# A two-layer graph network on one core: layer norms on centred rows, one root per half, z rows on ScalarE

## The chip, the cores and the metric

The kernel runs on 1 core of one Trainium2 chip. The metric is the time of one execution on the device in microseconds (us), lower is better. All data is float32. TensorE (PE) multiplies, with its weight loads shown as PEld; VectorE is DVE, ScalarE ACT, GpSimd POOL and SyncE SP.

## The reference

There are 50,000 nodes with 96 channels, 50,000 edges sorted by destination, and 4 edge attributes. The output is what remains after two residual blocks, each closed by a layer norm over the 96 channels:

```python
def _layernorm(x, axis=-1, eps=1e-05):
    m = jnp.mean(x, axis=axis, keepdims=True)
    v = jnp.var(x, axis=axis, keepdims=True)
    return (x - m) / jnp.sqrt(v + eps)
...
x = _layernorm(x + _L0_gnn_ref(x, edge_index, edge_attr_4, ...), axis=-1)
x = _layernorm(x + _L1_gnn_ref(x, edge_index, W1, b1, W2, b2, prelu_a), axis=-1)
```

The first block takes a message per edge (a matrix product over both end nodes and the edge features, ReLU, normalization over all edges), sums the messages per destination node and adds a node feature made in the same way. The second block is two graph convolutions. In each, a row h becomes h @ W, is scaled by deg^-1/2 at both ends of an edge, summed over the edges into a node and the node's own loop, gets a bias and goes through `where(x > 0, x, a * x)`. `deg` is a node's number of incoming edges plus one.

## The kernel before

The nodes are padded and cut into 98 halves of 512, each of four tiles of 128. A group is two halves. Four stages follow each other; each is a block in which every engine runs its own instruction list and meets the others at semaphores.

**Messages** (lines 123 to 803) gathers end nodes, makes the messages, stores them as `rows` in DRAM and works out the statistics over all edges. Out of them comes `comb`, a matrix of 98 x 193: 96 columns that give the row x + block, 96 that give the same row centred and times W1, and one that gives the degree. `comb` is the product of `shifts` and `ident_w1` (line 737); `ident_w1` holds an identity in its left half and the centred W1 in its right (lines 269, 368).

**Residual layer** (`first_layer`). For each half SP loads four windows of edge rows (L935) and the columns of x (L940). VectorE makes 0/1 masks of which edge goes to which node (`hots`, L980). TensorE sums the edges by products with these masks (L1063) and makes the node features (L1071). VectorE joins the sums, x and the features into y (L988, L993). TensorE multiplies y by comb (`products`, L1080), which puts per tile the row, the z row and the degree into PSUM. The layer norm follows: VectorE takes statistics and aggregates of the row (L1023, L1032), ScalarE takes the root of variance + eps (L1104) and two roots of degrees (L1107), VectorE makes two reciprocals, two scales and a lift (`scales_of`, L1003 to L1011), and ScalarE writes the x rows with scale and lift (L1116) and the z rows of tiles 0 and 1 (L1119); VectorE writes the z rows of tiles 2 and 3 (`high_z`, L1015). GpSimd stores both.

Both are scaled with the degree at once: x rows are kept times deg^1/2, z rows times deg^-1/2. The order is written out by hand, three halves deep. In step i VectorE does `hots(i+1)`, `sums_and_x(i)`, `scales_of(i-2)`, `add_own(i)`, `high_z(i-2)`, `statistics(i-1)` and `moments(i-1)`. ScalarE does `own_features(i)`, `rows_out(i-2)`, `square_roots(i-1)`. TensorE does `sum_edges(i)`, `own_features(i)`, `products(i-1)`. Most tiles have two buffers, windows and x columns three; the products of a half go into the PSUM banks of the half two before, so they wait until its x and z rows are read.

**First convolution** (`conv_layer`, layer 1). GpSimd gathers the z rows of the edges' source nodes (L1185), SP stores them as edge rows and loads windows of them (L1217); masks on VectorE (L1262) and three products a tile (L1349 to L1351) sum them; slopes on VectorE, a product with W2, and Copies with scale on ScalarE (L1404) give the next z rows. Ahead of the loop, the roots of the degrees are transposed on TensorE and written out.

**Second convolution** (layer 2). The same up to the sums. ScalarE makes the positive and the negative part (L1413, L1414), TensorE turns them back into rows (L1370 with an identity, L1371 with the slopes, `minus`), VectorE adds the stored x rows (`add_x`, L1280) and does the statistics (L1288, L1297, L1299), ScalarE the root (L1418), VectorE reciprocal and lift (L1306, L1308), ScalarE the output rows (L1426). In step i VectorE does `hots(i+1)`, `scales_of(i-2)`, `add_x(i-1)`, `statistics(i-1)`, `moments(i-1)`. SP issues the windows of a half when the sums three halves before are done, and then its x rows (L1222) when the y of three halves before is out (L1221).

Of the kernel before, what the change touches and what calls it, by code (L numbers as in the profile page):

```python
# [6 lines left out]
C = 96  # L7
# [49 lines left out]
def build_program(nc, n, a, out):  # L57
# [17 lines left out]
    with ExitStack() as ctx:  # L75
# [47 lines left out]
        with ExitStack() as c1:  # L123
# [129 lines left out]
            def _(dve):  # L253
# [552 lines left out]
        with ExitStack() as c3:  # L806
            z_res = c3.enter_context(nc.sbuf_tensor("z_res", [P, chunks, C], F32))
            with ExitStack() as c2:
                first_layer(nc, maker(c2, "l0_"), *semaphores(c2, "l0_"), c2, groups, chunks, a, rows, area, z_tab[0], x1_tab, bank,
                            iota_f, part_f, lo_i, flag_i, w_node, comb, msx, nsc, z_res, sqs, dinv)  # L810
# [67 lines left out]
def first_layer(nc, sb, sem, pair, ctx, groups, chunks, a, rows, area, z_tab, x1_tab, bank, iota_f, part_f,  # L878
                lo_i, flag_i, w_node, comb, msx, nsc, z_res, sqs, dinv):
# [13 lines left out]
    inv = sb("inv", [P, 2, HALF])  # L893
    to_x = sb("to_x", [P, 2, HALF])
    to_z = sb("to_z", [P, 2, HALF])
    lift = sb("lift", [P, 2, HALF])
    eps = sb("eps", [P, 1])
# [9 lines left out]
    ln_set, mv_set, roots, deg_root, rstd_set, dinv_set, scales, lifted = (  # L907
        sem(k) for k in ("ln_set", "mv_set", "roots", "deg_root", "rstd_set", "dinv_set", "scales", "lifted"))
    x_set, z_low, z_high, z_out, consts = (sem(k) for k in ("x_set", "z_low", "z_high", "z_out", "consts"))
# [52 lines left out]
    def _(dve):  # L962
        V = nc.vector
        V.memset(eps[:], EPS).then_inc(consts, 1)
# [30 lines left out]
        def scales_of(h):  # L995
# [15 lines left out]
            V.scalar_tensor_tensor(lift[:, s], mv[:, s, :, 0], -1.0, to_x[:, s], ALU.mult, ALU.mult).then_inc(lifted, 1)  # L1011

        def high_z(h):
            for u in (2, 3):
                V.tensor_scalar(z_res[:, h * HALF + u, :], of_tile(h, u)[:, C:2 * C], to_z[:, h % 2, u:u + 1], None, ALU.mult).then_inc(z_high, 1)  # L1015

        def statistics(h):
            s = h % 2
            dve.wait_ge(rows_set, h + 1)
            if h >= 2:  # L1020
                dve.wait_ge(mv_set, HALF * (h - 1))
            for u in range(HALF):
                V.bn_stats(ln[:, s, u], of_tile(h, u)[:, 0:C]).then_inc(ln_set, 1)  # L1023

        def moments(h):
            s = h % 2
            if h >= 2:
                dve.wait_ge(lifted, h - 1)
                dve.wait_ge(roots, h - 1)
            for u in range(HALF):  # L1030
                dve.wait_ge(ln_set, HALF * h + u + 1)
                V.bn_aggr(mv[:, s, u, :], ln[:, s, u, :]).then_inc(mv_set, 1)  # L1032

        hots(0)
        for i in range(halves + 2):
# [8 lines left out]
            if i >= 2:  # L1044
                high_z(i - 2)
            if 1 <= i <= halves:
                statistics(i - 1)
                moments(i - 1)

    @block.tensor  # L1050
    def _(pe):
# [21 lines left out]
        def products(h):  # L1073
            pe.wait_ge(y_set, h + 1)
            if h >= 2:
                pe.wait_ge(x_set, HALF * (h - 1))
                pe.wait_ge(z_low, 2 * (h - 1))
                pe.wait_ge(z_high, 2 * (h - 1))
# [13 lines left out]
    def _(act):  # L1092
# [5 lines left out]

        def square_roots(h):
# [402 lines left out]
```

## Time and profile before

| | us |
|---|---|
| median of 3 runs | 2377.06 (2358.79 to 2405.14) |
| the profiled execution | 2363.99 |
| its span, first to last instruction | 2362.2 |
| PE busy | 2010.7 (85%) |
| DVE busy | 1591.4 (67%) |
| ACT busy | 907.2 (38%) |
| POOL busy | 1367.1 (58%) |

The stages follow one another in time: messages to about 795 us, the residual layer to 1236, the first convolution to about 1780, the second to the end. The shares above are averages over all of them. A timeline row gives the start, the duration and the form; a duration runs from issue to the last result, so rows of one engine overlap, and the time that an instruction holds its engine is the distance to the next start.

### The profile page before, as it was taken

To read this page: it belongs to the slowest core of one execution; us is meant where nothing else is said; L and a number is where in the kernel's file an instruction comes from. 1 tells how busy PE (TensorE), PEld (TensorE's weight loads), DVE (VectorE), ACT (ScalarE), POOL (GpSimd) and SP (SyncE) were. 2 spreads that over 40 slices of the span, in tenths; PEclk is the share of its full clock that TensorE was granted. 3 is DMA by queue.
4 is the path that set the end of the run, shared out by engine and by line. 5 is a ranking of instruction groups with operands and counts; after the bars stand their busy time and mean duration, and the time that the engine had idled before them with its cause. 6 is when DMAs were issued, how large, how long until landed. Compare 5 with 4: busy or idle time off the path is not lost. (4 is left out here: it accounts for less than half of the span.)

```text
span 2362.2 us, 52716 instructions
## 1 busy us (share of the span) xinstructions
PE 2010.7 (85%) x14240; PEld 1769.1 (75%) x14240; DVE 1591.4 (67%) x6424; ACT 907.2 (38%) x2552; POOL 1367.1 (58%) x1485
## 2 busy tenths in 40 slices
PE   8799999999996599999973887888881988989887
PEld 4578887777785477777762887888881988888887
DVE  8745566566667799999982665656661666666666
ACT  6423233332332266666650221212120545545545
POOL 6777677776610033333337777777736777767660
PEclk9988799999998699999995888889885999999988
DMA  2356576666653377777754777777754888998885
GB/s 62 97 132 153 134 172 154 157 158 156 156 136 87 101 204 204 206 204 204 205 162 101 179 181 177 181 178 179 176 139 97 202 207 199 207 196 198 199 196 129
DMA packets 565711, 387.80 MB, mean 164 GB/s; under 512 B 363473, under 2 KB 511081, under 8 KB 565438
## 3 DMA queue, kind: packets, MB, share of 16 engines
q1 hardware_dynamic: 355340, 224.37, 36.7%
q0 software_dynamic: 53440, 101.51, 18.2%
q10 hardware_dynamic: 156658, 58.70, 10.9%
q8 instruction: 120, 1.97, 0.3%
q14 instruction: 153, 1.25, 0.2%
HBM read 248.79 MB, written 135.55 MB: 163 GB/s over the span
## 5 line engine op out<-in xcount | busy, mean ns | idle before, releaser
L1185 POOL DMA_INDIRECT l_g_rows<-z,ends_i x784 | 747.0, 953 | 315.1 <-issue 231.9
L1349 PE MATMUL bank<-ident,z_res 128*96 128x128 f32 x1568 | 341.3, 302 | 214.8 <-DVE l_hot L1262 214.5
L1262 DVE TENSOR_SCALAR l_hot<-iota_i,l_win 96x128 f32<-96x128 int32 x1568 | 333.5, 297 | 282.0 <-DMA l_win<-rows 280.6
L585 POOL DMA_INDIRECT msg<-in_x,ends_i x392 | 371.7, 948 | 124.7 <-issue 119.2
L1349 PEld LDWEIGHTS bank<-ident,z_res 128*96 128x96 f32 x1568 | 237.5, 183 | 227.2 <-DVE l_hot L1262 144.3
L1350 PE MATMUL bank<-l_hot,l_win 97*96 97x128 f32 x1568 | 334.8, 298 | 0.0
L1351 PE MATMUL bank<-l_hot,l_win 96*96 96x128 f32 x1568 | 334.3, 298 | 0.0
L949 POOL DMA_DIRECT2D x<-l_x_rows x98 | 73.6, 751 | 371.5 <-ACT l_x_rows L1116 371.5
L1404 ACT ACTIVATE z_res<-bank,dinv 128x96 f32<-128x96 f32 x392 | 101.3, 341 | 438.4 <-PE bank L1360 413.6
L1351 PEld LDWEIGHTS bank<-l_hot,l_win 96*96 96x96 f32 x1568 | 244.5, 184 | 0.0
L1350 PEld LDWEIGHTS bank<-l_hot,l_win 97*96 97x96 f32 x1568 | 244.5, 184 | 0.0
L393 DVE COPY g_cols<-bank 96x512 f32<-96x512 f32 x98 | 67.3, 687 | 244.2 <-PE bank L696 228.8
L1080 PEld LDWEIGHTS bank<-comb,l_y 98*128 98x128 f32 x784 | 125.5, 189 | 102.4 <-issue 102.4
L1063 PE MATMUL bank<-l_hot,l_win 96*97 96x128 f32 x1568 | 190.1, 275 | 13.7 <-DVE l_hot L980 13.7
L1063 PEld LDWEIGHTS bank<-l_hot,l_win 96*97 96x97 f32 x1568 | 184.2, 166 | 15.8 <-issue 15.4
L1426 ACT ACTIVATE l_o_rows<-l_y,l_lift,l_inv 128x96 f32<-128x96 f32 x392 | 150.7, 456 | 90.3 <-DVE l_lift L1308 89.7
L756 ACT ACTIVATE msg<-bank 128x384 f32 (+1 forms) x98 | 48.2, 492 | 352.8 <-PE bank L657 352.8
L383 DVE TENSOR_SCALAR hot_x<-dst_i,dinv,node_w 96x128 f32<-96x128 int32 x588 | 160.6, 355 | 16.7 <-DMA dst_i<-in_dst_row 13.4
L1080 PE MATMUL bank<-comb,l_y 98*128 98x193 f32 x784 | 151.2, 336 | 23.4 <-issue 20.2
L696 PE MATMUL bank<-hot_x,x_win 96*96 96x128 f32 x1176 | 161.9, 293 | 7.1 <-DMA x_win<-in_x 7.1
L655 PE MATMUL bank<-w_src,g_cols 96*128 96x96 f32 x784 | 158.9, 285 | 7.1 <-issue 7.1
L598 POOL DMA_INDIRECT g_dst<-in_x,ends_i x98 | 94.9, 969 | 112.5 <-PE bank L696 88.3
(213 smaller groups left out, 4128.0 us busy)
## 6 DMA issues: line engine op xcount, KB each, us to landing
l_win<-rows SPq DMA_DIRECT2D x1176, 73.5 KB, 1.9
rows<-l_g_rows SPq DMA_DIRECT2D x98, 384.0 KB, 5.7
x_win<-in_x SPq DMA_DIRECT2D x294, 72.0 KB
rows<-msg ACTq DMA_DIRECT2D x49, 392.0 KB
xc<-in_xT SPq DMA_DIRECT2D x98, 192.0 KB
l_xc<-in_xT SPq DMA_DIRECT2D x98, 192.0 KB, 2.8
x<-l_x_rows POOLq DMA_DIRECT2D x98, 192.0 KB, 3.0
z<-z_res POOLq DMA_DIRECT2D x98, 192.0 KB, 3.5
```

The costliest lines, as they stand in the source:

```text
L383: V.tensor_scalar(hot_x[0:XP, w, u * P:(u + 1) * P], dst_i[:, u * P:(u + 1) * P], firsts[0:XP, bass.ds(at + u, 1)], node_w[0:XP, w:w + 1], ...
L585: nc.gpsimd.indirect_dma_start(msg[:, c, 0:C], None, a["x"], bass.IndirectOffsetOnAxis(ends_i[:, 0, c:c + 1], axis=0)).then_inc(gathered[g ...
L655: T.matmul(o, g_cols[:, 0, e], w_src[:], start=True, stop=False)
L696: last = T.matmul(ps_d[0:C, u * P:(u + 1) * P], x_win[:, q, u, w, :], hot_x[0:XP, w, u * P:(u + 1) * P], start=(w == 0), stop=(w == XW - 1))
L1063: last = T.matmul(ps_a[h % 2][0:C + 1, u * P:(u + 1) * P], win[:, h % WS, u, w, 0:C + 1], hot[0:XP, h % 2, u * XW + w, :], start=(w == 0), ...
L1080: last = T.matmul(of_tile(h, u), y[:, h % 2, u * P:(u + 1) * P], comb[:], start=True, stop=True)
L1185: nc.gpsimd.indirect_dma_start(g_rows[:, g % GS, u, :], None, z_of, bass.IndirectOffsetOnAxis(ends_i[:, 0, c:c + 1], axis=0)).then_inc(gat ...
L1262: V.tensor_scalar(hot[0:XP, h % 2, u * XW + w, :], iota_i[0:XP, :], float((h * HALF + u) * P), win[0:XP, s, u, w, DST:DST + 1], ALU.add, A ...
L1349: T.matmul(to, z_res[:, h * HALF + u, :], ident[:], start=True, stop=False)
L1350: T.matmul(to, win[0:C + 1, h % WS, u, 0, 0:C], hot[0:C + 1, s, u * XW, :], start=False, stop=False)
L1351: last = T.matmul(to, win[0:XP, h % WS, u, 1, 0:C], hot[0:XP, s, u * XW + 1, :], start=False, stop=True)
L1426: nc.scalar.activation(o_rows[:, h % OS, u], y[:, s, u], ACT.Identity, bias=lift[:, s, u:u + 1], scale=inv[:, s, u:u + 1]).then_inc(o_set, 1)
```

## The change

The left half of `ident_w1` becomes the centring matrix, identity minus 1/96, so the rows that `products` gives have mean zero, and no lift is needed. In the residual layer the degree is copied as it is, and the root is taken of (variance + eps) x degree, which gives the scale of the z rows by one reciprocal; that times the degree is the scale of the x rows. The variances of tiles 0 to 2 still come from VectorE's statistics; that of tile 3 comes from a Square with an accumulator output on ScalarE (`last_variance`). All z rows are written by ScalarE. In the second convolution `plus` and `minus` contain the centring, the variances are four products of y with itself that add up along the row, and the lift is gone. x1 is kept centred. Since `sqs` now holds degrees, a root of all of them stands ahead of the first convolution, and `dinv` becomes their reciprocal there.

```diff
-                step(V.tensor_copy(ident_w1[:, 0:C], ident[0:C, 0:C]))
...
+                step(V.tensor_copy(ident_w1[:, 0:C], centre[:]))
...
@@ first_layer, pool
-            pool.wait_ge(z_low, 2 * (h + 1))
-            pool.wait_ge(z_high, 2 * (h + 1))
+            pool.wait_ge(z_set, HALF * (h + 1))
...
@@ first_layer, vector
-                dve.wait_ge(z_low, 2 * (h - 1))
-                dve.wait_ge(z_high, 2 * (h - 1))
-            V.reciprocal(inv[:, s], dev[:, s]).then_inc(rstd_set, 1)
-            dve.wait_ge(deg_root, 2 * h + 2)
-            V.reciprocal(dinv[:, four], sqs[:, four]).then_inc(dinv_set, 1)
-            dve.wait_ge(rstd_set, h + 1)
-            V.tensor_tensor(to_x[:, s], inv[:, s], sqs[:, four], ALU.mult).then_inc(scales, 1)
-            dve.wait_ge(dinv_set, h + 1)
-            V.tensor_tensor(to_z[:, s], inv[:, s], dinv[:, four], ALU.mult).then_inc(scales, 1)
-            dve.wait_ge(scales, 2 * h + 2)
-            V.scalar_tensor_tensor(lift[:, s], mv[:, s, :, 0], -1.0, to_x[:, s], ALU.mult, ALU.mult).then_inc(lifted, 1)
-
-        def high_z(h):
...
+                dve.wait_ge(z_set, HALF * (h - 1))
+            V.reciprocal(to_z[:, s], dev[:, s]).then_inc(to_z_set, 1)
+            dve.wait_ge(to_z_set, h + 1)
+            V.tensor_tensor(to_x[:, s], to_z[:, s], sqs[:, four], ALU.mult).then_inc(to_x_set, 1)
+
+        def variances(h):
             s = h % 2
             dve.wait_ge(rows_set, h + 1)
             if h >= 2:
...
+                dve.wait_ge(mv_set, (HALF - 1) * (h - 1))
+                dve.wait_ge(var_deg, h - 1)
+            for u in (2, 0, 1):
                 V.bn_stats(ln[:, s, u], of_tile(h, u)[:, 0:C]).then_inc(ln_set, 1)
...
+            for i, u in enumerate((2, 0, 1)):
+                dve.wait_ge(ln_set, (HALF - 1) * h + i + 1)
                 V.bn_aggr(mv[:, s, u, :], ln[:, s, u, :]).then_inc(mv_set, 1)
+            dve.wait_ge(mv_set, (HALF - 1) * (h + 1))
+            dve.wait_ge(own_var, h + 1)
+            dve.wait_ge(degs, 2 * h + 2)
+            if h >= 2:
+                dve.wait_ge(to_z_set, h - 1)
+            V.scalar_tensor_tensor(dev[:, s], mv[:, s, :, 1], EPS, sqs[:, h * HALF:(h + 1) * HALF], ALU.add, ALU.mult).then_inc(var_deg, 1)
...
             if i < halves:
                 add_own(i)
-            if i >= 2:
-                high_z(i - 2)
             if 1 <= i <= halves:
-                statistics(i - 1)
-                moments(i - 1)
+                variances(i - 1)
...
@@ first_layer, scalar
+        def last_variance(h):
+            s = h % 2
+            act.wait_ge(ln_set, (HALF - 1) * h + 1)
+            if h >= 2:
+                act.wait_ge(var_deg, h - 1)
+            if h:
+                act.wait_ge(own_var, h)
+            nc.scalar.activation(squares[:], of_tile(h, HALF - 1)[:, 0:C], ACT.Square, scale=C ** -0.5, accum_out=mv[:, s, HALF - 1, 1:2]).then_inc(own_var, 1)
+            for j in (1, 0):
+                if j == 0:
+                    act.wait_ge(ln_set, (HALF - 1) * (h + 1))
+                both = ps_r[s][j][:, 0:2 * wide_c].rearrange("p (t c) -> p t c", t=2)
+                nc.scalar.activation(sqs[:, h * HALF + 2 * j:h * HALF + 2 * j + 2], both[:, :, 2 * C], ACT.Copy).then_inc(degs, 1)
+
         def square_roots(h):
...
+            act.wait_ge(var_deg, h + 1)
+            nc.scalar.activation(dev[:, h % 2], dev[:, h % 2], ACT.Sqrt).then_inc(roots, 1)
 
         def rows_out(h):
             s = h % 2
-            act.wait_ge(lifted, h + 1)
+            act.wait_ge(to_x_set, h + 1)
...
+            for u in range(HALF):
+                nc.scalar.activation(z_res[:, h * HALF + u, :], of_tile(h, u)[:, C:2 * C], ACT.Copy, scale=to_z[:, s, u:u + 1]).then_inc(z_set, 1)
+                nc.scalar.activation(x_rows[:, h % OS, u], of_tile(h, u)[:, 0:C], ACT.Copy, scale=to_x[:, s, u:u + 1]).then_inc(x_set, 1)
...
             if i >= 2:
                 rows_out(i - 2)
             if 1 <= i <= halves:
+                last_variance(i - 1)
                 square_roots(i - 1)
...
@@ conv_layer, vector
-            V.tensor_tensor(dinv[:], dinv[:], dinv[:], ALU.mult).then_inc(consts, 1)
+            V.reciprocal(dinv[:], sqs[:]).then_inc(consts, 1)
...
+            V.tensor_scalar(plus[:], ident[0:C, 0:C], 1.0 / C, None, ALU.subtract).then_inc(consts, 1)
...
+            V.tensor_scalar(minus[:], plus[:], slope[:, 0:1], -1.0, ALU.mult, ALU.mult).then_inc(consts, 1)
...
-                V.bn_stats(ln[:, s, u], y[:, s, u]).then_inc(ln_set, 1)
...
+                if h or u >= 2:
+                    dve.wait_ge(var_set, HALF * h + u - 1)
+                V.scalar_tensor_tensor(squares[:, u % 2], y[:, s, u], 1.0 / C, y[:, s, u], ALU.mult, ALU.mult, accum_out=var[:, s, u:u + 1]).then_inc(var_set, 1)
+            dve.wait_ge(var_set, HALF * (h + 1))
+            if h >= 2:
+                dve.wait_ge(rstd_set, h - 1)
+            V.tensor_tensor(dev[:, s], var[:, s], sqs[:, h * HALF:(h + 1) * HALF], ALU.add).then_inc(shifted, 1)
...
-            dve.wait_ge(rstd_set, h + 1)
-            V.scalar_tensor_tensor(lift[:, s], mv[:, s, :, 0], -1.0, inv[:, s], ALU.mult, ALU.mult).then_inc(lifted, 1)
...
@@ conv_layer, tensor and scalar
-                T.matmul(to, part[:, s, 0, u * P:(u + 1) * P], ident[0:C, 0:C], start=True, stop=False)
+                T.matmul(to, part[:, s, 0, u * P:(u + 1) * P], plus[:], start=True, stop=False)
...
+            nc.scalar.activation(root[:], sqs[:], ACT.Sqrt).then_inc(rooted, 1)
...
-                nc.scalar.activation(o_rows[:, h % OS, u], y[:, s, u], ACT.Identity, bias=lift[:, s, u:u + 1], scale=inv[:, s, u:u + 1]).then_inc(o_set, 1)
+                nc.scalar.activation(o_rows[:, h % OS, u], y[:, s, u], ACT.Copy, scale=inv[:, s, u:u + 1]).then_inc(o_set, 1)
```

## Rows read from the trace of the kernel before

**Rows 1.** Windows: length; PE, PEld, DVE, ACT, POOL; granted clock; DMA share; GB/s.

```profile
795.00:1226.00 431.00, 407.73 (x2538) 327.54 (x2539) 422.00 (x1730) 265.20 (x956) 140.47 (x189) 0.99 0.69 200
900.00:1150.00 250.00, 236.63 (x1482) 189.68 (x1482) 247.76 (x1025) 157.40 (x571) 85.08 (x114) 1.00 0.71 205
1780.00:2362.00 582.00, 477.24 (x3920) 471.11 (x3920) 358.09 (x1963) 273.14 (x686) 372.45 (x392) 0.89 0.81 185
```

**Rows 2.** Timeline of VectorE, residual layer, one period: start us, us, instruction, [idle before].

```profile
1000.96 1.19 DVE L980 SCALAR_TENSOR_TENSOR l_hot<-l_win,l_numbers 96x1024 f32<-96x1024 f32 x1
1002.07 0.74 DVE L988 SCALAR_TENSOR_TENSOR l_y<-bank,msx,l_xc 97x512 f32<-97x512 f32 x1
1002.73 0.16 DVE L1003 RECIPROCAL l_inv<-l_dev 128x4 f32<-128x4 f32 x1
...
1002.93 0.16 DVE L1007 TENSOR_TENSOR l_to_x<-l_inv,sqs 128x4 f32<-128x4 f32 x1
...
1003.20 0.16 DVE L1011 SCALAR_TENSOR_TENSOR l_lift<-l_mv,l_to_x 128x4 f32<-128x4 f32 x1
1003.28 0.75 DVE L993 SCALAR_TENSOR_TENSOR l_y<-l_own,nsc,l_y 96x512 f32<-96x512 f32 x1
1003.95 0.53 DVE L1015 TENSOR_SCALAR z_res<-bank,l_to_z 128x96 f32<-128x96 f32 x2
1004.40 0.74 DVE L1023 BATCH_NORM_STATS2 l_ln<-bank 128x6 f32<-128x96 f32 x4
1005.07 0.36 DVE L1032 BATCH_NORM_AGGREGATE l_mv<-l_ln 128x2 f32<-128x6 f32 x4
1005.34 1.19 DVE L980 SCALAR_TENSOR_TENSOR l_hot<-l_win,l_numbers 96x1024 f32<-96x1024 f32 x1
```

**Rows 3.** Timeline of ScalarE in the same period.

```profile
1003.39 0.34 ACT L1119 ACTIVATE z_res<-bank,l_to_z 128x96 f32<-128x96 f32 x1 [1.43 <-DVE l_lift L1011]
1003.63 0.42 ACT L1116 ACTIVATE l_x_rows<-bank,l_lift,l_to_x 128x96 f32<-128x96 f32 x1
...
1004.17 1.10 ACT L1116 ACTIVATE l_x_rows<-bank,l_lift,l_to_x 128x96 f32<-128x96 f32 x3
1005.46 0.30 ACT L1104 ACTIVATE l_dev<-l_mv,l_eps 128x4 f32<-128x4 f32 x1 [0.19 <-DVE l_mv L1032]
1005.66 0.21 ACT L1107 ACTIVATE sqs<-bank 128x2 f32<-128x2 f32 x2
```

**Rows 4.** Timeline of TensorE in the same period.

```profile
1004.11 1.03 PE L1071 MATMUL bank<-l_xc,w_node 97*96 97x512 f32 x2
1005.37 1.55 PE L1080 MATMUL bank<-comb,l_y 98*128 98x193 f32 x8 [0.23 <-issue]
1006.75 1.91 PE L1063 MATMUL bank<-l_hot,l_win 96*97 96x128 f32 x16
```

**Rows 5.** Timeline of ScalarE, first convolution, four Copies with scale.

```profile
1503.78 1.03 ACT L1404 ACTIVATE z_res<-bank,dinv 128x96 f32<-128x96 f32 x4 [2.48 <-PE bank L1360]
```

**Rows 6.** Timeline of ScalarE, second convolution, two long instructions in a row.

```profile
2001.32 0.59 ACT L1413 ACTIVATE l_part<-bank 96x512 f32<-96x512 f32 x1 [0.52 <-PE bank L1351]
...
2001.82 0.58 ACT L1414 ACTIVATE l_part<-bank 96x512 f32<-96x512 f32 x1
```

**Rows 7.** Timeline of VectorE, second convolution, one half.

```profile
2002.84 1.65 DVE L1262 TENSOR_SCALAR l_hot<-iota_i,l_win 96x128 f32<-96x128 int32 x8 [2.37 <-DMA l_win<-rows]
2004.42 0.17 DVE L1306 RECIPROCAL l_inv<-l_dev 128x4 f32<-128x4 f32 x1
...
2004.73 0.56 DVE L1280 TENSOR_TENSOR l_y<-bank,l_x_rows 128x384 f32<-128x384 f32 x1
...
2006.45 1.71 DVE L1262 TENSOR_SCALAR l_hot<-iota_i,l_win 96x128 f32<-96x128 int32 x8
```

**Rows 8.** What SP's queue waited for, 1850 to 2300 us: total, times, longest.

```profile
SPq L1222 <- DVE l_y L1280: 157.6, 76, 4.6
```

**Rows 9.** Groups of ScalarE instructions, whole trace: busy us, mean ns, idle before.

```profile
L749 ACT ACT_TABLE_LOAD x1 | 1.3, 1283 | 0.0
```

More of the change, by code:

```diff
@@ L892, in first_layer @@
     dev = sb("dev", [P, 2, HALF])
-    inv = sb("inv", [P, 2, HALF])
     to_x = sb("to_x", [P, 2, HALF])
     to_z = sb("to_z", [P, 2, HALF])
-    lift = sb("lift", [P, 2, HALF])
-    eps = sb("eps", [P, 1])
+    squares = sb("squares", [P, C])
     x_rows = sb("x_rows", [P, OS, HALF, C])
@@ L906, in first_layer @@
         sem(k) for k in ("hot_set", "summed", "own_ps", "own_relu", "y1", "y_set", "rows_set"))
-    ln_set, mv_set, roots, deg_root, rstd_set, dinv_set, scales, lifted = (
-        sem(k) for k in ("ln_set", "mv_set", "roots", "deg_root", "rstd_set", "dinv_set", "scales", "lifted"))
-    x_set, z_low, z_high, z_out, consts = (sem(k) for k in ("x_set", "z_low", "z_high", "z_out", "consts"))
+    ln_set, mv_set, own_var, degs, var_deg, roots, to_z_set, to_x_set = (
+        sem(k) for k in ("ln_set", "mv_set", "own_var", "degs", "var_deg", "roots", "to_z_set", "to_x_set"))
+    x_set, z_set, z_out, consts = (sem(k) for k in ("x_set", "z_set", "z_out", "consts"))
     big_in, big_hot, big_sum, big_acc, big_zero, big_key, big_out = (
@@ L963, in _ @@
         V = nc.vector
-        V.memset(eps[:], EPS).then_inc(consts, 1)
+        V.memset(squares[:], 0.0).then_inc(consts, 1)
         V.memset(xc[C:C + 1], 1.0).then_inc(consts, 1)
@@ L1076, in products @@
                 pe.wait_ge(x_set, HALF * (h - 1))
-                pe.wait_ge(z_low, 2 * (h - 1))
-                pe.wait_ge(z_high, 2 * (h - 1))
+                pe.wait_ge(z_set, HALF * (h - 1))
+                pe.wait_ge(ln_set, (HALF - 1) * (h - 1))
+                pe.wait_ge(own_var, h - 1)
             for u in range(HALF):
@@ L1109, in rows_out @@
+        def square_roots(h):
+            act.wait_ge(var_deg, h + 1)
+            nc.scalar.activation(dev[:, h % 2], dev[:, h % 2], ACT.Sqrt).then_inc(roots, 1)
         def rows_out(h):
             s = h % 2
-            act.wait_ge(lifted, h + 1)
+            act.wait_ge(to_x_set, h + 1)
             if h >= OS:
                 act.wait_ge(x_out[h % OS], 16 * (h // OS))
-            def x_row(u):
-                nc.scalar.activation(x_rows[:, h % OS, u], of_tile(h, u)[:, 0:C], ACT.Identity,
-                                     bias=lift[:, s, u:u + 1], scale=to_x[:, s, u:u + 1]).then_inc(x_set, 1)
@@ L1149, in conv_layer @@
         o_rows = sb("o_rows", [P, OS, HALF, C])
+        plus = sb("plus", [C, C])
         minus = sb("minus", [C, C])
-        ln = sb("ln", [P, 2, HALF, 6])
-        mv = sb("mv", [P, 2, HALF, 2])
+        squares = sb("squares", [P, 2, C])
+        var = sb("var", [P, 2, HALF])
         dev = sb("dev", [P, 2, HALF])
         inv = sb("inv", [P, 2, HALF])
-        lift = sb("lift", [P, 2, HALF])
     sums = sb("sums", [P, R])
@@ L1174, in conv_layer @@
     blocks = [(b, min(P, chunks - b * P)) for b in range(-(-chunks // P))]
-    sq_cols = sb("sq_cols", [P, len(blocks), P]) if layer == 1 else None
+    if layer == 1:
+        sq_cols = sb("sq_cols", [P, len(blocks), P])
+        root = sb("root", [P, chunks])
     block = ctx.enter_context(nc.Block())
@@ L1280, in add_x, with variances @@
             V.tensor_tensor(y[:, s].rearrange("p t c -> p (t c)"), ps_z[s][:, 0:HALF * C], x_rows[:, h % XS].rearrange("p t c -> p (t c)"), ALU.add).then_inc(y_set, 1)
-        def statistics(h):
+        def variances(h):
             s = h % 2
@@ L1321, in _ @@
                 add_x(i - 1)
-                statistics(i - 1)
-                moments(i - 1)
+                variances(i - 1)
     @block.tensor
@@ L1332, in _ @@
                     pe.wait_ge(sq_set, b - 1)
-                T.transpose(bank[4 + b % 2][0:tiles, 0:P], sqs[:, b * P:b * P + tiles], ident[:]).then_inc(sq_ps, 1)
+                T.transpose(bank[4 + b % 2][0:tiles, 0:P], root[:, b * P:b * P + tiles], ident[:]).then_inc(sq_ps, 1)
             pe.wait_ge(sq_set, len(blocks))
@@ L1387, in _ @@
     def _(act):
+        if layer == 1:
+            nc.scalar.activation(root[:], sqs[:], ACT.Sqrt).then_inc(rooted, 1)
         flag = act.value_load(flag_i[0:1, 0:1], min_val=0, max_val=1)
```

59 lines of the change are left out of this document (13 added, 46 removed).

## The prediction

> **What bounds the kernel now.** I read the busy time by stage first, because a mean over the whole program mixes stages with different limits. The diff leaves alone the stage that makes the messages, apart from one constant, and the loop of the first convolution. It changes the loop of the residual layer (795 to 1226 us) and that of the second convolution (1780 to 2362 us). In the middle of the first, VectorE is busy for 247.8 of 250 us, TensorE for 236.6, ScalarE for 157.4 [rows 1]: VectorE sets the pace, TensorE is 5% behind it, ScalarE has a third of its time free. In the second nobody is full: TensorE 477 of 582 us, VectorE 358, and the DMA engines' share is 0.81.
>
> Then I took the timeline of VectorE over one period. The mask instruction L980 starts at 1000.96 and again at 1005.34: 4.38 us for one half of 512 nodes, and everything between starts as soon as the one ahead lets it [rows 2]. ScalarE starts its rows once L1011 has made the lift, and is idle 1.43 us before them [rows 3]. The statistics on VectorE wait for nobody: before the change no VectorE instruction of a period needs what ScalarE does in the same period, but for a square root that has long been taken. Hence its 99%.
>
> **The change, residual layer, engine by engine.** Per half VectorE loses two z rows (0.45 us from L1015 to L1023), one of four BN statistics and one of four aggregates (0.67 / 4 and 0.27 / 4, so 0.23), and the second reciprocal, one product and the lift; it gains one small product of variance and degree. By start-to-start times it then has 1.11 (mask) + 0.66 (y) + 0.20 (reciprocal, and the product that waits for it) + 0.08 + 0.67 (own part) + 0.50 + 0.20 (three statistics, three aggregates) + 0.16 (the last result must be out) + 0.08 = 3.66 us, 0.72 less than now [rows 2]. Were VectorE's load all, TensorE would take over at 0.947 x 4.38 = 4.15 us [rows 1].
>
> ScalarE gets two more z rows and a Square with an accumulator output. The x rows lose their bias: an Identity with bias and scale takes 0.42 us, a Copy with scale 0.34 [rows 3]. Four such Copies in the first convolution take 1.03 us, so one starts every (1.03 - 0.34) / 3 = 0.23 us [rows 5]. Eight cost 7 x 0.23 + 0.34 = 1.95 us; the six of now take from 1003.39 to 1005.27, 1.88 us. With own part 0.50, Square 0.30, degrees 0.21 and root 0.20 ScalarE stays near 3.1 us a half: not its load, its place counts.
>
> **The new wait.** The small product in variances() (dev from mv and sqs) waits for own_var and degs, and ScalarE gives those for half i-1 only after rows_out(i-2), which waits for the scales of half i-2, which VectorE makes in this same period after mask and y. Queued behind that waiting product on VectorE are the next mask, and with it TensorE's next edge sums, the next y and the next scales. So one period is now a closed chain VectorE to ScalarE to VectorE. From the start of that product:
> - to the start of the next mask, as L1011 to L993: 0.08
> - mask 1.11, y 0.66, reciprocal until its product starts 0.20 [rows 2]
> - that product and the hand-over to ScalarE, as L1011 at 1003.20 to L1119 at 1003.39: 0.19 [rows 2, 3]
> - eight rows at 0.23: 1.84 [rows 5]
> - Square with constant scale until the next may start: 512 columns take 0.50 from L1413 to L1414, and a column costs (0.59 - 0.16) / 510 = 0.85 ns, so 0.50 - 416 x 0.00085 = 0.15 [rows 3, 6]
> - writing out the accumulator: no row shows it. At least 0; at most a whole small ACTIVATE that nothing overlaps, 0.30 as L1104. I take 0.15, one ACTIVATE as short as L1107 [rows 3]
> - the two Copies of the degrees, as the two of L1107: 0.21; hand-over to VectorE 0.04 [rows 3]
>
> Sum 4.63 us against 4.38. The root of the product (0.2 us) hides under the mask; it would cost its 0.2 if the mask were shorter than 0.4. VectorE's own work ahead of the product is done after 2.13 + 0.67 + 0.70 + 0.16 = 3.66, so the statistics are no longer what is late, and VectorE should stand idle 0.97 us in each period. TensorE's products of the next half wait for the same rows as now and have 0.5 us to spare. Lower end: accumulator 0, 4.48. Upper end: accumulator 0.30, Square not overlapped (+0.09), rows at 0.24 (+0.08): 4.95. Over 97 periods that is **+24 us**, between +10 and +55.
>
> Here a rule of the skill meets the rows. A z row costs 0.45 / 2 = 0.23 us on VectorE and 0.23 us on ScalarE [rows 2, 5], so moving two is even in engine time and costs 0.46 us on the chain; left where they were, the chain would be 4.17, below 4.38. The Trainium skill ("ScalarE: Activation LUTs", Rules for kernel authors) says to multiply on VectorE and not on ScalarE. It argues by speed, which these rows do not show for float32 out of PSUM; by its speed the move would lose more than the even trade.
>
> **The change, second convolution.** Its period is set by a ring: VectorE's masks after the windows land (L1262, 2002.84), reciprocal and lift (2004.42), y (2004.73), and when y is out SP may load x rows and the windows behind them. SP's queue waits for that y for 157.6 us, in 76 of 82 halves [rows 7, 8]. That ring spans two halves. The change takes the lift and its wait out: 0.31 becomes 0.09, so 0.22 for two halves, at most 0.22 x 49 = -11 us. The DMA engines are at 0.81 of the stage [rows 1], so transfers asked for earlier will partly land no earlier: I take **-5**, about half. The variances: four statistics, four aggregates and the sum take from 2005.29 to 2006.45, 1.16 us. Now each of four squares with two SBUF inputs: 512 columns hold VectorE 0.67 us (L993), a column costs (0.75 - 0.16) / 508 = 1.16 ns, so 0.67 - 0.48 = 0.19 each, 0.76, plus 0.2 for the last result and the sum, plus four accumulator outputs of 0 to 0.16: 0.96 to 1.60 [rows 2, 7]. The cover is VectorE's wait for windows ahead of the masks, 2.37 us in the half shown [rows 7]; in halves whose windows are there already it would delay the masks. If the cover is gone in one half of two, 0.4 x 49 = +20. The rows show no penalty for two SBUF inputs: L993 has them and takes what L988, with one in PSUM, takes (0.75, 0.74) [rows 2]. The Trainium skill ("Vector Engine (DVE) Microarchitecture Reference", Points that are easy to get wrong) says that this very form with two inputs wider than bf16 runs at half throughput. By that rule the squares would cost 4 x 0.11 = 0.44 us more a half and my -5 would be about 0.
>
> ScalarE's output rows lose a bias too; it idles before its parts. TensorE keeps count and shapes, with other constants. Off the loops: a root over 392 columns ahead of the first convolution, a reciprocal in place of a product, two small constants; 392 columns at 0.85 to 1.16 ns, under 1 us together, beside the gathers that must all land before the first window. I take nothing; without that cover, 1 us.
>
> **Sum:** profiled execution 2364.0 us (span 2362.2) + 24 - 5 = 2383. The median of three runs is 13 above the profiled one (2377), which would make 2396; I name 2390, between them. It is slower than before by 0.8%, inside the 2% that a measurement of this kernel can tell from no change.
>
> **Rivals.**
> 1. Slower by over 2%. The accumulator output empties ScalarE's pipeline ahead of and behind it. Place: between the last x row and the product of variance and degree. From 4.87 us a period (0.49 x 97 = 47 us) it decides; with the upper end 4.95 and no help from the second convolution: 2364 + 55 + 0 = 2419, by the median 2432. For it: nothing in the trace bounds that output well. Against: ScalarE's small instructions overlap now (two in 0.21 us). TensorE's idle time grows by 0.5 us a period; its granted clock was 1.00 with 0.23 us of idle [rows 1, 4], and 0.89 in the second convolution where it waits longer. That would come on top. Chance 0.20.
> 2. Faster. Rows and tail on ScalarE take at most 2.1 us instead of 2.35 (a row every 0.195 us), so the ring is no longer than now and TensorE sets 4.15: -0.23 x 97 = -22, and the full -11 behind: 2331, by the median 2344. For it: VectorE really has 0.72 us less. Against: four Copies in a row at 0.23, measured. Chance 0.15.
> 3. The change does not do what it says: Square needs another table than Sqrt, then two loads of 1.28 us a half, +250 us, 2614. After the load at L749 Relu, Identity, Copy and Sqrt go on in turn with no other [rows 9]. Chance 0.02.
>
> Forecast 0.63. Range: the forecast's own ends are 2364 + 10 - 11 = 2363 and 2377 + 55 = 2432; I reach down to 2350, halfway into rival 2, and up to 2432, the end of rival 1. Faster by over 2% needs -47 us, more than rival 2 has, 0.07; slower by over 2% rivals 1 and 3, 0.22; within 0.71.
>
> **What would show it.** In the residual layer: period 4.63; VectorE idle about 1 us before the small product, released by ScalarE's Copies of the degrees; the Square 0.23 us behind the last x row; ScalarE idle before its first z row still above 0.5 us; VectorE busy near 80%. In the second convolution: y 0.09 us behind the reciprocal, stage shorter by 5 us. Wrong if VectorE has no idle time there, if the small product waits for its own aggregates, or if TensorE's edge sums are the ones waited for.

## The result, and the profile after

The changed kernel takes 2402.7 us, the kernel before 2377.7 (medians of 20 runs each). The ratio of undisturbed runs, which leaves the slow executions out and so is not the quotient of the medians, is 1.017, with a 95% interval from 1.013 to 1.021. It is slower; whether by more than 2% the interval leaves open. Its size depends on the measure: the medians are 25 us apart, the ratio would make it 41. I had named 2390 and "slower by 0.8%".

The profiled execution has a span of 2402.6 us, 40.4 more than that of before. I cut both by the first and last start of instructions that both have:

| stretch | before | after | difference |
|---|---|---|---|
| start to first mask of the residual layer (messages) | 795.2 | 811.9 | +16.7 |
| residual layer, first to last mask (97 periods) | 425.4 | 467.0 | +41.6 |
| last mask there to first of the first convolution | 59.7 | 60.8 | +1.1 |
| first convolution, first mask to last z row | 493.1 | 489.9 | -3.2 |
| to the first y of the second convolution | 56.4 | 57.0 | +0.6 |
| second convolution, first to last y | 522.5 | 507.1 | -15.4 |
| tail | 9.9 | 8.9 | -1.0 |

The first line is spread, not the change: in the profiled executions of the twelve experiments that line ran from 780.8 to 830.6 us with practically the same code ahead of it. So the change is +42 in the residual layer and -15 in the second convolution; their sum, +27, is close to the 25 between the medians. The two are not equally firm. The residual layer takes 466.7 to 468.0 us in seven executions that leave it as changed, and 425.4 and 425.0 in two of the kernel before. The second convolution's level differs from chip to chip, and the record does not say whether these two profiled executions ran on one chip; its -15 is taken up again in (6).

The view of one source line, here of the mask in the residual layer (shortest, median and longest ns, first and last start) and of the y in the second convolution:

```profile
L977 DVE SCALAR_TENSOR_TENSOR l_hot<-l_win,l_numbers x98: 1211/1222/1223, 811.9 to 1278.9; 96x1024 f32<-96x1024 f32 x98
```

```profile
L1271 DVE TENSOR_TENSOR l_y<-bank,l_x_rows x98: 517/557/558, 1886.6 to 2393.7; 128x384 f32<-128x384 f32 x98
```

Now the middle of the residual layer, in the windows view, beside that of before [rows 1]:

```profile
900.00:1150.00 250.00, 226.37 (x1341) 168.81 (x1342) 187.69 (x617) 154.38 (x720) 77.60 (x104) 1.00 0.66 185
```

VectorE's busy time fell from 247.8 to 187.7 us of 250, and it did not get faster for it: TensorE's fell too, from 236.6 to 226.4. The granted clock is 1.00 in both, the full 2.4 GHz, and ScalarE is about as busy as before. No engine is full any more. The waits view of the same stretch says what took the place (engine, line, whom it waited for: total us, times, longest):

```profile
ACT z_res L1108 <- DVE l_to_x L1001: 72.9, 51, 1.8
DVE l_dev L1019 <- ACT sqs L1096: 61.0, 52, 1.5
...
PEld bank L1047 <- DVE l_hot L977: 32.1, 52, 1.0
```

ScalarE and VectorE wait for each other, 51 and 52 times: ScalarE's first z row for the scales (L1001), VectorE's product of variance and degree (L1019) for the Copies of the degrees (L1096). That is a ring. One period of it, VectorE's timeline against [rows 2]:

```profile
1099.25 1.22 DVE L977 SCALAR_TENSOR_TENSOR l_hot<-l_win,l_numbers 96x1024 f32<-96x1024 f32 x1
1100.39 0.74 DVE L985 SCALAR_TENSOR_TENSOR l_y<-bank,msx,l_xc 97x512 f32<-97x512 f32 x1
1101.05 0.16 DVE L999 RECIPROCAL l_to_z<-l_dev 128x4 f32<-128x4 f32 x1
1101.25 0.16 DVE L1001 TENSOR_TENSOR l_to_x<-l_to_z,sqs 128x4 f32<-128x4 f32 x1
1101.34 0.75 DVE L990 SCALAR_TENSOR_TENSOR l_y<-l_own,nsc,l_y 96x512 f32<-96x512 f32 x1
1102.01 0.58 DVE L1010 BATCH_NORM_STATS2 l_ln<-bank 128x6 f32<-128x96 f32 x3
1102.51 0.29 DVE L1013 BATCH_NORM_AGGREGATE l_mv<-l_ln 128x2 f32<-128x6 f32 x3
1103.97 0.16 DVE L1019 SCALAR_TENSOR_TENSOR l_dev<-l_mv,sqs 128x4 f32<-128x4 f32 x1 [1.17 <-ACT sqs L1096]
1104.09 1.22 DVE L977 SCALAR_TENSOR_TENSOR l_hot<-l_win,l_numbers 96x1024 f32<-96x1024 f32 x1
```

The mask L977 starts at 1099.25 and at 1104.09, 4.84 us later (4.81 is the mean over the stage). Behind the three aggregates VectorE stands still for 1.17 us. ScalarE in the same period, against [rows 3]:

```profile
1101.45 0.34 ACT L1108 ACTIVATE z_res<-bank,l_to_z 128x96 f32<-128x96 f32 x1 [1.43 <-DVE l_to_x L1001]
1101.68 0.33 ACT L1109 ACTIVATE l_x_rows<-bank,l_to_x 128x96 f32<-128x96 f32 x1
...
1103.03 0.38 ACT L1109 ACTIVATE l_x_rows<-bank,l_to_x 128x96 f32<-128x96 f32 x1
1103.25 0.30 ACT L1091 ACTIVATE l_squares<-bank 128x96 f32<-128x96 f32 x1
1103.38 0.26 ACT L1091 ACTIVATION_READ_ACCUMULATOR l_squares<-bank 128x1 f32 x1
1103.47 0.29 ACT L1096 ACTIVATE sqs<-bank 128x2 f32<-128x2 f32 x2
1104.17 0.21 ACT L1100 ACTIVATE l_dev<-l_dev 128x4 f32<-128x4 f32 x1 [0.40 <-DVE l_dev L1019]
```

Eight rows without a bias, then the Square, the instruction that writes out its accumulator, and the two Copies. And TensorE, which waits 0.31 us for each mask:

```profile
1100.52 1.99 PE L1047 MATMUL bank<-l_hot,l_win 96*97 96x128 f32 x16 [0.31 <-DVE l_hot L977]
1102.35 1.02 PE L1055 MATMUL bank<-l_xc,w_node 97*96 97x512 f32 x2
1103.51 1.55 PE L1065 MATMUL bank<-comb,l_y 98*128 98x193 f32 x8
```

VectorE's timeline in the second convolution: y now starts right behind the reciprocal (before, 0.31 us behind it [rows 7]), and the squares, each with its accumulator read, start 0.18 us apart from the second on:

```profile
2100.78 1.72 DVE L1253 TENSOR_SCALAR l_hot<-iota_i,l_win 96x128 f32<-96x128 int32 x8 [2.43 <-DMA l_win<-rows]
2102.42 0.16 DVE L1292 RECIPROCAL l_inv<-l_dev 128x4 f32<-128x4 f32 x1
2102.51 0.52 DVE L1271 TENSOR_TENSOR l_y<-bank,l_x_rows 128x384 f32<-128x384 f32 x1
2103.06 0.33 DVE L1281 SCALAR_TENSOR_TENSOR l_squares<-l_y 128x96 f32<-128x96 f32 x1
2103.32 0.08 DVE L1281 DVE_READ_ACCUMULATOR l_squares<-l_y 128x1 f32 x1
2103.32 0.25 DVE L1281 SCALAR_TENSOR_TENSOR l_squares<-l_y 128x96 f32<-128x96 f32 x1
...
2103.50 0.25 DVE L1281 SCALAR_TENSOR_TENSOR l_squares<-l_y 128x96 f32<-128x96 f32 x1
...
2103.97 0.16 DVE L1285 TENSOR_TENSOR l_dev<-l_var,sqs 128x4 f32<-128x4 f32 x1
2104.05 1.65 DVE L1253 TENSOR_SCALAR l_hot<-iota_i,l_win 96x128 f32<-96x128 int32 x8
```

### The profile page after: what moved, and what is told of

The parts are those of the page before. It is cut to its first block and busy times, and to the rows that moved or that the text cites. A ratio compares the mean times of both kernels' runs of the same rounds, so it can differ in the third digit from the quotient of the medians.

```text
span 2402.6 us, 52327 instructions
## 1 busy us (share of the span) xinstructions
PE 2035.1 (85%) x14240; PEld 1762.4 (73%) x14240; DVE 1486.3 (62%) x5739; ACT 893.6 (37%) x2945; POOL 1367.6 (57%) x1485
## 5 line engine op out<-in xcount | busy, mean ns | idle before, releaser
L1335 PE MATMUL bank<-l_hot,l_win 96*96 96x128 f32 x1568 | 328.9, 294 | 0.0
L1047 PE MATMUL bank<-l_hot,l_win 96*97 96x128 f32 x1568 | 196.3, 279 | 43.4 <-DVE l_hot L977 43.4
L1047 PEld LDWEIGHTS bank<-l_hot,l_win 96*97 96x97 f32 x1568 | 175.8, 165 | 72.3 <-DVE l_hot L977 57.2
L1108 ACT ACTIVATE z_res<-bank,l_to_z 128x96 f32<-128x96 f32 x392 | 138.8, 354 | 135.5 <-DVE l_to_x L1001 135.4
```

The lines of the kernel that those rows point to most:

```text
L1047: last = T.matmul(ps_a[h % 2][0:C + 1, u * P:(u + 1) * P], win[:, h % WS, u, w, 0:C + 1], hot[0:XP, h % 2, u * XW + w, :], start=(w == 0), ...
L1108: nc.scalar.activation(z_res[:, h * HALF + u, :], of_tile(h, u)[:, C:2 * C], ACT.Copy, scale=to_z[:, s, u:u + 1]).then_inc(z_set, 1)
L1335: last = T.matmul(to, win[0:XP, h % WS, u, 1, 0:C], hot[0:XP, s, u * XW + 1, :], start=False, stop=True)
```

## The experiments

All are against the changed kernel; a ratio is to the kernel before, run beside it. "Residual layer" and "second convolution" are the stretches of the table above. The twelve ran in three groups of four, each group on a chip of its own: the first group is 1 to 4, the second 5, 6 and the first runs of 7 and 8, the third the second runs of 7 and 8, then 9 and 10. Stretches of the second convolution are compared inside a group only. The residual layer's period is the same on every chip: 4.81 to 4.83 in all seven executions that leave it as changed. A stage is read from the one profiled execution of each kernel; the kernels of 6 to 9 ran only that once, so no ratio is given for them.

**1. The changed kernel once more.**

> The changed kernel once more, to see how far its stages move from one execution to the next. My theory: in the residual layer one half takes 4.81 to 4.84 us whatever the execution, because a closed chain of engine times sets it; the message stage, whose code is the same as before, ended 17 us later in the profiled run only by the spread of that stage, and moves by 5 to 20 us between executions. Rival: the message stage is really slower in the changed kernel, so its end lies again near 812 us and not near 795.

Measured: ratio 1.012 [1.001, 1.023], residual layer 467.2 us (4.816 a half), messages to 830.6. The residual layer repeats to 0.2 us here. The message stretch moved by another 19 us with the same code, and the kernel before, once more (6), needed 822.6 for it instead of 795.2. Kernels with the changed message code also needed only 798.9 (5) and 780.8 (7, first run): the rival falls.

**2. The small product behind the next mask.** The same instruction with the same four waits, issued one mask later:

```diff
                 V.bn_aggr(mv[:, s, u, :], ln[:, s, u, :]).then_inc(mv_set, 1)
+
+        def variance_by_degree(h):
+            s = h % 2
             dve.wait_ge(mv_set, (HALF - 1) * (h + 1))
...
             if i + 1 < halves:
                 hots(i + 1)
+            if i >= 2:
+                variance_by_degree(i - 2)
             if i < halves:
                 sums_and_x(i)
```

> The product of variance and degree moves on VectorE from behind the variances to behind the next mask. Nothing else changes. My theory: the closed chain loses the mask (1.14 us of 4.84), so it is 3.70, VectorE's own work is 3.7 to 3.8 with no wait, and TensorE sets the period at 4.15 to 4.25. The residual layer is 55 to 65 us shorter than in the changed kernel, the whole about 2340 to 2350, 25 to 40 us under the kernel before. Rival: the stage is held by ScalarE's load or by PSUM banks that come free late; then the period stays above 4.6 and the time above 2385.

Measured: 2347.9 us, ratio 0.977 [0.967, 0.987]; residual layer 379.9 us, 3.916 a half, 87 us less than as changed and 45 less than before. Nothing was taken off any engine, so the loss was not load but the place of one wait. The stage gained more than I expected, because TensorE's floor is lower than I had put it. Its timeline shows it without a gap, 3.91 us from one block of edge sums to the next:

```profile
1100.27 1.91 PE L1052 MATMUL bank<-l_hot,l_win 96*97 96x128 f32 x16
1102.01 1.02 PE L1060 MATMUL bank<-l_xc,w_node 97*96 97x512 f32 x2
1102.88 1.47 PE L1070 MATMUL bank<-comb,l_y 98*128 98x193 f32 x8
1104.18 1.91 PE L1052 MATMUL bank<-l_hot,l_win 96*97 96x128 f32 x16
```

VectorE's product is there between mask and y, with no idle time in front, and what VectorE waits for now is the own part, 0.28 us for ScalarE's L1087, which comes behind TensorE's node features. First VectorE's timeline, then ScalarE's row:

```profile
1101.19 1.21 DVE L977 SCALAR_TENSOR_TENSOR l_hot<-l_win,l_numbers 96x1024 f32<-96x1024 f32 x1
1102.33 0.15 DVE L1022 SCALAR_TENSOR_TENSOR l_dev<-l_mv,sqs 128x4 f32<-128x4 f32 x1
1102.40 0.74 DVE L985 SCALAR_TENSOR_TENSOR l_y<-bank,msx,l_xc 97x512 f32<-97x512 f32 x1
...
1103.70 0.75 DVE L990 SCALAR_TENSOR_TENSOR l_y<-l_own,nsc,l_y 96x512 f32<-96x512 f32 x1 [0.28 <-ACT l_own L1087]
```

```profile
1103.07 0.59 ACT L1087 ACTIVATE l_own<-bank 96x512 f32<-96x512 f32 x1 [0.36 <-PE bank L1060]
```

**3. Two z rows back on VectorE**, as `high_z` of the kernel before, behind the own part; ScalarE's x rows of tiles 2 and 3 wait for them again, as before.

```diff
+            for u in (2, 3):
+                V.tensor_scalar(z_res[:, h * HALF + u, :], of_tile(h, u)[:, C:2 * C], to_z[:, h % 2, u:u + 1], None, ALU.mult).then_inc(z_high, 1)
...
+                if u == 2:
+                    act.wait_ge(z_high, 2 * (h + 1))
```

> The z rows of tiles 2 and 3 go back to VectorE; everything else as in the changed kernel. My theory: the chain is 2 x 0.23 us shorter, 4.38 us, while VectorE's own load rises from 3.7 to 4.15: period 4.38 to 4.42, residual layer 40 us shorter than in the changed kernel, whole about 2360, near the kernel before. Rival, engine load decides: VectorE gets 0.45 us more work, so the period does not fall, or rises.

Measured: ratio 1.002 [0.996, 1.007]; residual layer 441.8, 4.555 a half: 25 us shorter than as changed, though VectorE has 0.45 us more to do in each period and ScalarE less. That refutes the rival of engine load. But it is 0.26 us a half, not 0.46. The rest is in ScalarE's timeline: its x rows of tiles 2 and 3 wait for VectorE's z rows, which come behind the own part. First VectorE's timeline, then ScalarE's:

```profile
1100.48 0.53 DVE L1007 TENSOR_SCALAR z_res<-bank,l_to_z 128x96 f32<-128x96 f32 x2
```

```profile
1100.60 1.02 ACT L1121 ACTIVATE l_x_rows<-bank,l_to_x 128x96 f32<-128x96 f32 x3
1101.51 0.25 ACT L1100 ACTIVATE l_squares<-bank 128x96 f32<-128x96 f32 x1
```

The z rows start at 1100.48 and take 0.53 us, and the three x rows, two of which need them, take 1.02 us where 0.23 between starts would make it 0.80. The ring then runs over VectorE's own part instead of ScalarE's two z rows; I had left this out.

**4. The wait for the degrees last.**

```diff
             dve.wait_ge(mv_set, (HALF - 1) * (h + 1))
-            dve.wait_ge(own_var, h + 1)
-            dve.wait_ge(degs, 2 * h + 2)
             if h >= 2:
                 dve.wait_ge(to_z_set, h - 1)
+            dve.wait_ge(own_var, h + 1)
+            dve.wait_ge(degs, 2 * h + 2)
```

> Ahead of the product of variance and degree the four waits are put in another order, so that the wait for the degrees is the last. From the end of the last Copy of the degrees to the product the changed kernel takes 0.21 us, where I had set 0.04. Theory A: the wait instruction that stands behind the one for the degrees costs it; the gap becomes 0.15 or less, period 4.78 or less, 6 us or more less in all. Theory B: the gap is the way of ScalarE's small result; nothing changes: gap 0.21, period 4.84.

Measured: ratio 1.012 [1.003, 1.021]; residual layer 460.7, 4.749 a half, 6.5 us less in the stage, and a gap of 0.15 us where it was 0.21, from the end of the Copies at 1105.43 + 0.29 to the product at 1105.87:

```profile
1105.43 0.29 ACT L1096 ACTIVATE sqs<-bank 128x2 f32<-128x2 f32 x2
```

```profile
1105.87 0.16 DVE L1019 SCALAR_TENSOR_TENSOR l_dev<-l_mv,sqs 128x4 f32<-128x4 f32 x1 [1.09 <-ACT sqs L1096]
```

The stage, which is 466.7 to 468.0 us in all executions with the old order, decides for theory A by its own numbers; the whole time is too coarse for 6 us. Taking the one wait whose semaphore has long been reached out from behind the open ones saved 0.06 to 0.07 us a half on this path. It is not a price that such a wait has everywhere. In experiment 2 VectorE's own part also has one behind its open wait (for `y1`, reached at 1102.40 + 0.74 = 1103.14), and it starts at 1103.70, 0.04 us after ScalarE's L1087 has ended at 1103.07 + 0.59. Why it cost something here and nothing visible there is open.

**5. No Square.** Four statistics and four aggregates on VectorE, no accumulator output on ScalarE:

```diff
-            for u in (2, 0, 1):
+            for u in (2, 3, 0, 1):
                 V.bn_stats(ln[:, s, u], of_tile(h, u)[:, 0:C]).then_inc(ln_set, 1)
...
-            nc.scalar.activation(squares[:], of_tile(h, HALF - 1)[:, 0:C], ACT.Square, scale=C ** -0.5, accum_out=mv[:, s, HALF - 1, 1:2]).then_inc(own_var, 1)
```

> The fourth variance of the residual layer goes back to VectorE's statistics; no Square and no accumulator output on ScalarE. All else as in the changed kernel. My theory: the chain loses what lies between the start of the Square and that of the first Copy of the degrees, 0.22 us, so the period is 4.60 (from 4.815); VectorE has 0.23 us more and still waits some 0.7. Rival: the accumulator output costs more than its rows show, because the degrees wait for ScalarE's results to drain; then the period falls below 4.5. It is also the base for the second convolution, which it leaves as changed.

Measured: 2379.7 us, ratio 1.004 [0.998, 1.011]; residual layer 434.9, 4.484 a half. Square and accumulator output together cost the ring 0.33 us, of which their starts account for 0.22; the gap from the last Copy to the product fell by another 0.11, with the wait for the Square's result gone. That is not the 4.60 of my theory, and under the 4.5 that the rival set, so the rival is partly right: the pair costs half as much again as its rows show. That it is the drain of ScalarE's results was not shown; one of the four waits went too.

```profile
1102.24 0.36 DVE L1013 BATCH_NORM_AGGREGATE l_mv<-l_ln 128x2 f32<-128x6 f32 x4
1103.19 0.16 DVE L1018 SCALAR_TENSOR_TENSOR l_dev<-l_mv,sqs 128x4 f32<-128x4 f32 x1 [0.59 <-DVE l_mv L1013]
```

```profile
1102.81 0.28 ACT L1091 ACTIVATE sqs<-bank 128x2 f32<-128x2 f32 x2
```

The product at 1103.19 comes 0.10 us after the Copies end at 1103.09. The view puts its 0.59 us of idle time down to L1013, which had long been done: a wait for several semaphores is put down by inference, and the Copies are the only thing near.

**6. The kernel before once more.**

> The kernel before once more, for its stages on the chip on which the next three run. My theory: residual layer 4.39 us a half as always; messages anywhere from 795 to 830 us, since five executions of the same message code ended between 795 and 831; the second convolution (first to last y) some 15 us longer than in kernels with the new tail on the same chip, thus 545 to 555 if those take 533 to 537 here too. Rival: the 15 us between the two profiled runs are spread of the DMA engines; then it lies within 5 us of the others.

Measured: residual layer 425.0 (4.381 a half), second convolution 536.5, against 520.0 in the run without Square, whose second convolution is as changed. So the difference of 15.4 us of the two profiled runs came again, as 16.5 on one chip. The level differs by more than that from group to group (507, 520, 531, 534 for the same code). In the first group four kernels with this same part gave 533.4 to 536.7, a spread of 3.3. What stays open is the base: the run without Square is one execution, the shortest of its group here, and so is the base of the third group; neither was repeated, and a short one would lift every difference in 6 to 9.

**7. The lift back in the second convolution**, twice.

```diff
             V.reciprocal(inv[:, s], dev[:, s]).then_inc(rstd_set, 1)
+            dve.wait_ge(rstd_set, h + 1)
+            V.scalar_tensor_tensor(lift[:, s], var[:, s], -1.0, inv[:, s], ALU.mult, ALU.mult).then_inc(lifted, 1)
```

> In the second convolution a product as small as the lift, with its wait for the reciprocal, stands again behind the reciprocal, and ScalarE's output rows wait for it. What it gives is not used. All else as in the changed kernel. Theory A: the gain of 15 us in this stage is the lift that no longer delays y, and with it SP's loads; with the lift back the stage is 9 to 15 us longer than in the run without Square. Theory B: the gain is from ScalarE's rows without bias (0.37 us a half less); the stage stays within 4 us.

> The lift back in the second convolution, once more, because one execution each gave +12 us for this and +10 us for the statistics, together more than the 16 us between before and after. Theory A, the lift on the ring of loads: stage 8 to 13 us over the base of this call. Theory B, spread: within 4 us.

Measured: 532.1 against 520.0 in the second group, 541.2 against 531.1 in the third: +12 and +10 us. Both lie in theory A's range and outside theory B's. One small product with its wait, 0.22 us ahead of y, would be worth 0.22 x 49 = 11 us if all of it counted once in two halves, and that fits both. The edit does a second thing, though: ScalarE's output rows wait for the lift too, as before the change. In the whole trace y waits for their buffer for 7.2 and 9.9 us in the two executions of the kernel before, for 5.5 and 0.7 us with the lift back, and never in the others. So a part of the first +12 can be these rows; in the second run they explain under 1 of 10.

**8. The statistics back**, twice; four `bn_stats` and four `bn_aggr` for the four squares.

> In the second convolution the variances come from four statistics and four aggregates again; the lift stays out. Four squares with their accumulator outputs hold VectorE 1.10 us from y to the next mask, the statistics held it 1.16 us. My theory: the two are even, the stage stays within 4 us of the run without Square. Rival: the squares are part of the gain, and the stage gets 5 us or more longer.

> The statistics back in the second convolution, once more. If squares are even with statistics, as their rows say, the stage is within 4 us of the base of this call and the 10 us seen were spread; if squares are part of the gain it is 7 us or more over it.

Measured: 530.3 against 520.0, and 535.9 against 531.1: +10 and +5 us. From y to the next mask the squares hold VectorE 1.54 us (2102.51 to 2104.05), the statistics with their y 1.72 [rows 7]. I had called them even; by the first run they are not, the second stands between my bounds. Inconclusive, with a sign for the squares.

**9. A bias of zero back** on ScalarE's output rows.

```diff
-                nc.scalar.activation(o_rows[:, h % OS, u], y[:, s, u], ACT.Copy, scale=inv[:, s, u:u + 1]).then_inc(o_set, 1)
+                nc.scalar.activation(o_rows[:, h % OS, u], y[:, s, u], ACT.Identity, bias=zero[:, 0:1], scale=inv[:, s, u:u + 1]).then_inc(o_set, 1)
```

> ScalarE's output rows of the second convolution are Identity with a bias of zero again, 0.37 us a half more on ScalarE; lift and statistics stay out. My theory: ScalarE waits for TensorE ahead of its parts in most halves, so the stage is within 4 us of the base. Rival: these rows feed the next y through its buffer, and the stage is 7 us or more longer.

Measured: 543.8 against 531.1, +13 us, in one execution. That is outside what I expected, and as the rival said in size. But the rival's mechanism is not there: no y is put down to these rows. What the trace does show is that ScalarE's root, which stands behind them, now waits for them 33 times between 1880 and 2340 us, 17.5 us in all, and never in the base; but VectorE's reciprocal waits for a root only three times in either. SP's queue waits longer for y, as this view shows for it and for its base, and how 0.37 us of ScalarE gets there was not found:

```profile
SPq L1212 <- DVE l_y L1274: 179.5, 74, 5.4
```

```profile
SPq L1216 <- DVE l_y L1276: 154.4, 74, 4.9
```

The three parts put back singly add up to more than 25 us where all at once are 16: either they are not independent or single executions scatter by more than the 3.3 us of the first group. This stage's 15 us can't be dealt out among them from these runs. That the lift has a part in it was found twice, in one execution each.

**10. The fastest once more.**

> The kernel with the product of variance and degree behind the next mask, once more and on another chip if it falls so: it is the fastest so far and the base for the second convolution in the next three. Expected: residual layer 3.92 us a half, ratio to the kernel before 0.965 to 0.985.

Measured: 2334.5 us against 2394.2, ratio 0.975 [0.968, 0.982]; residual layer 379.7, 3.914 a half. Both measurements agree: this kernel beats the one before, and in the first group the changed one too (ratios 0.977 and 1.012).

## Why the prediction was right, and where it missed

**The ring**: right. The new wait is where it was put, VectorE idles in front of the product, TensorE waits for masks, and taking the mask out of the ring (2) removes the loss with no work taken away.

**Its sum**: too small, 4.63 for 4.84, so +24 us for +42. Term by term from the timelines above: product to mask 0.12 for 0.08; mask 1.14 for 1.11; y 0.66 and reciprocal 0.20 as said; product and hand-over 0.20 for 0.19; eight rows 1.80 for 1.84; Square 0.13 for 0.15; accumulator output 0.09 for 0.15; two Copies 0.29 for 0.21; hand-over to VectorE 0.21 for 0.04. The step that missed most is the last. The rows that I took 0.04 from are hand-overs from VectorE to ScalarE [rows 2, 3]; the one in the ring goes from ScalarE to VectorE, behind an accumulator output, and none of the rows read from before shows it. Of its 0.17 us too much, 0.06 went with the order of the waits (4), and 0.11 with the Square (5). The two Copies missed by another 0.08; I had read them from two square roots. The bounds, 4.48 to 4.95, held it by luck: their room was meant for the accumulator output, which needed less than I gave it, and was used up by the hand-over. Rival 1 named the accumulator output that empties ScalarE and 4.87 as its point. The period came near it; the starts of ScalarE's rows show no such drain, 0.22 us ahead of the Square and 0.09 behind the output, and only the 0.11 of (5) may belong to it.

**VectorE's own work, 3.66, and its idle time, 0.97**: it idled 1.17, and 4.84 - 1.17 = 3.67. So it was busy for 75% (187.7 of 250 us) and not for nearly 80%.

**TensorE's floor, 4.15**: wrong. I took it from TensorE's busy share [rows 1], but ends of matmuls are modelled and reach into the next start. Experiment 2 ran TensorE without a gap at 3.91. The term never entered the forecast, only rival 2. That rival did not add up either: with rows and tail at 2.1 us the ring is 4.63 - 2.35 + 2.1 = 4.38, the period of before, so TensorE could not have set a shorter one, and its -22 did not follow from its condition.

**ScalarE's z rows against VectorE's**: that moving them back would give 4.17 on the ring, and so let VectorE or TensorE lead at 4.38 or less, missed: 4.555 was measured (3), because the way over `z_high` was left out. Two z rows on VectorE were the better choice for this order of work, by 25 us, and not by speed: by starts a row costs 0.23 us on either engine [rows 2, 5]. The Trainium skill ("ScalarE: Activation LUTs", Rules for kernel authors) says to multiply on VectorE. Its advice would have led to the better kernel here, though its reason, a higher speed in bf16, is not the one at work.

**Second convolution, -5**: the sign and the ring were right, the size was not: -15 and -16. The step that failed is the halving for busy DMA engines: with the lift alone put back the stage took 10 to 12 us more (7), as much as the full 11. That leaves 4 to 5 us of the 15; "nothing" for the output rows and the squares may have been too little, which (8) and (9) point to but do not settle.

**Two SBUF inputs at full rate**: a square with its accumulator output takes 0.25 us, as a statistic over the same columns does, and the next starts 0.18 later. Had each cost the 0.11 us more that I worked out for the other case, the squares would start 0.30 apart. The Trainium skill ("Vector Engine (DVE) Microarchitecture Reference", Points that are easy to get wrong) gives half throughput for this form. That does not show here; the trace decides against it.

**No table load**: right. Square, Copy, Relu and Sqrt take turns without a load between them; the whole trace after holds the same two loads, both ahead of the residual layer:

```profile
L746 ACT ACT_TABLE_LOAD x1 | 1.3, 1283 | 0.7 <-PEq L1481 0.7
L749 ACT ACT_TABLE_LOAD x1 | 1.3, 1283 | 0.0
```

**The whole**: +24 - 5 = +19 against +42 - 15 = +27. Two terms were too small with opposite signs, so the total is off by 8 where they are off by 18 and 10. That is luck.

## What to carry to other kernels

Before moving work to an engine with free time, write down who waits for whom inside one period: a wait that closes a ring between two engines turns their times from a maximum into a sum, and here it cost 0.43 us a half while the change took 0.7 us of work from the engine that was full. Where such a ring stands, move the waiting instruction past the longest piece of independent work behind it; that one move turned a loss of 1 to 2% into a gain of 2.4%. And take an engine's floor from start-to-start distances, not from its busy share.

## What the runs showed of the hardware

- The order of four waits ahead of one instruction was worth 0.06 to 0.07 us a period (4.816 to 4.749 us): the one whose semaphore had long been reached moved from behind the open ones to ahead of them. In another place on VectorE a reached wait behind an open one left a hand-over of 0.04 us.
- An accumulator output is an instruction of its own: on ScalarE 0.26 us, with 0.09 to the next start; on VectorE 0.08 us, and the next square starts with it. Together with its Square it cost a ring 0.33 us, not the 0.22 of its starts.
- ScalarE's Copies out of PSUM with scale get longer one after the other, 0.34 for the first of eight and 0.38 for the last, while their starts stay 0.22 to 0.23 us apart.
- A mask of 96 x 1024 took 1.22 us in the changed kernel and 1.19 before, same instruction and same shape; why is open.
